# Two graph layers on one core: place 0's last strip in two pieces behind place 1's row sums, the last panel units in halves, other places in the order of loads

## Chip, core and metric

One core of a Trainium2 chip runs the whole program. The metric is device time in microseconds (us), the median of several executions; the profile is one further execution.

## What is computed

The input is a feature matrix x of 4096 x 128 and an adjacency matrix adj of 4096 x 4096 in float32 (64 MiB). Both layers multiply by the same matrix:

```python
d = adj.sum(axis=1) ** -0.5                        # layer 1: degrees
h = relu(layernorm(x))
x = x + ((adj * d[:, None] * d[None, :]) @ h) @ W.T
h = relu(layernorm(x))                             # layer 2
node = h @ W1                                      # 4096 x 16
z = einsum('nk,nkf->nf', node, einsum('nc,kcf->nkf', h, W2))
x = x + relu(adj @ z + node @ b)
```

The second layer can't begin before the first is done, since its layer norm works on the rows that the first has updated. In the first layer a feature row can't be scaled before its degree is known, and a degree is a sum over a whole row of adj.

## The kernel before

The matrix is cut into 8 groups of 512 rows. The first layer takes them in an order of "places": place 0 is group 7, place p is group p - 1. A step k is one tile of 128 rows, so place p holds the steps 4p to 4p + 3. TensorE holds the scaled features of the step (`feat`) and multiplies them with seven chunks of 512 columns of the transposed matrix, which it adds up in seven PSUM banks; an eighth chunk is done later. Each of these matmuls is float32 and stands in the trace as two instructions, so a step is 14 of them.

The chunks of a step come from two kinds of buffers. A `strip` is what step k reads to the right of its own place (and at later places some at the left), a slice of 128 rows, held in a ring of 22 slots of 512 columns. A panel unit is a block of 512 x 512 (1 MiB) in one of 13 `slots`. The panel of place q is the near part of its column: the units (q, q) to (q + 3, q), at most four.

The degrees of place 0 come from ScalarE, which sums four natural (not transposed) rows. Those of place q > 0 come from three parts: VectorE has added up the strips of the earlier places in `part` (`add_strip`, line 711); it adds the panel units of place q in `near` as they land and then the part of `part` (`column_sum`, line 722); and for q = 1 to 3 ScalarE sums a far part of the natural rows. TensorE then sums `col_sum` over its 128 partitions with four matmuls of one column (`row_sums`, line 921). VectorE and ScalarE turn the result into coefficients (`degrees`, line 740) and ScalarE scales four tiles of x (`features`), and only then the first step of place q can be multiplied. In short: panel landed, column sum, row sums, coefficients, features, step 4q.

All large loads go through one queue, in the order in which SyncE issues them; SyncE waits in order too. `load_strip` waits until the ring slots are free: `s_step` counts multiplied steps and `s_strip_added` added strips. Worked out from the ring's rule, which is the same before and after, strip 6 waits for step 3 to be multiplied, strip 7 for step 4, strip 11 for step 7, strip 15 for step 10. The loads around the change are, before, far part 1, panel 1, strips 4 to 6, far part 2 (after ScalarE has summed far part 1), strip 7, panel 2, strips 8 to 11, far part 3, panel 3, strips 12 to 15; panel 4 waits for step 11 to be multiplied.

Where TensorE stands in line for the row sums is written out in its loop: up to place 3 behind the last step of the place before, from place 4 on behind the second chunk of that step:

```python
if k % G == G - 1 and k // G + 1 > E and c == 1:   # line 950, G = 4, E = 3
    row_sums(k // G + 1)
...
if k % G == G - 1 and k // G + 1 <= E:             # line 954
    row_sums(k // G + 1)
```

Behind the 28 steps the first layer is finished (line 1049 and on), and the second follows: the mixing products with W2, and then eight chunks in which each matrix unit is split into a high and a low part.

Of the kernel before, what the change touches and what calls it, by code (L numbers as in the profile page):

```python
# [60 lines left out]
def two_graph_layers(nc, x_in, adj, adj_t, w_t, w1, w2, b, out):  # L61
# [13 lines left out]
    NM = NC - 1  # L75
    LATE = (E + 2) * G
    assert F == P and NC == 8 and NU == 8 and G == UJ

    with ExitStack() as ctx:
# [102 lines left out]
        s_far = [sem(f"far_landed{i}") for i in range(3)]  # L182
        s_panel = [[sem(f"panel_landed{h}{i}") for i in range(E + 1)] for h in range(2)]
        s_ring = [sem(f"strip_landed{i}") for i in range(RS)]
        s_unit = [sem(f"unit_landed{i}") for i in range(NU)]
# [64 lines left out]
        def strip_runs(k):  # L250

            p = k // G
            if p == NM:
                return []
            runs = [(0, p - E - 1)] if p > E + 1 else []
            return runs + ([(p, NM)] if p < NM else [])
# [36 lines left out]
        def ring_landed(k):  # L293
            return 16 * sum(len(strip_runs(j)) for j in range(k % RS, k + 1, RS))

# [17 lines left out]
        def _(sp):  # L313
# [6 lines left out]
            def load_strip(k):  # L320
                used = ring_after(k)
                if used > 0:
                    sp.wait_ge(s_step, used)
                    sp.wait_ge(s_strip_added, min(used, G * NM))
                slot, a = strip_base(k), tile_of(k) * P
                for c, d in strip_runs(k):
                    sp.dma_start(strips[:, slot:slot + d - c, :], adj_t[a:a + P, c * CH:d * CH])\
                        .then_inc(s_ring[k % RS], 16)
                    slot += d - c

            def load_far(q):
# [6 lines left out]
            def load_panel(q):  # L338
                c = group_at(q) * CH
                for i, p in enumerate(panel_places(q)):  # L340
                    sp.dma_start(slots[:, UNIT_SLOT[p, q], :].rearrange("p (j i) -> p j i", j=UJ),  # L341
                                 adj_u[group_at(p)][:, :, c:c + CH]).then_inc(s_panel[q % 2][i], 16)

# [317 lines left out]
        def _(dve):  # L661
# [49 lines left out]
            def add_strip(k):  # L711
                p = k // G
                dve.wait_ge(s_ring[k % RS], ring_landed(k))
                if k > 0:
                    dve.wait_ge(s_strip_added, k)
                dst = part[:, p * CH:NM * CH]
                if k == 0:
                    nc.vector.tensor_copy(dst, strip_ahead(k)).then_inc(s_strip_added, 1)
                else:
                    nc.vector.tensor_tensor(dst, dst, strip_ahead(k), ALU.add).then_inc(s_strip_added, 1)  # L720

            def column_sum(q):

                first = True
                for i, p in enumerate(panel_places(q)):
                    held = slots[:, UNIT_SLOT[p, q], :]
                    dve.wait_ge(s_panel[q % 2][i], panel_landed(q, i))
                    low, high = held[:, 0:2 * CH], held[:, 2 * CH:4 * CH]
                    if first:
# [4 lines left out]
                    first = False  # L734
                then(nc.vector.tensor_tensor(near[:, 0:CH], near[:, 0:CH], near[:, CH:2 * CH], ALU.add), v)
                dve.wait_ge(s_strip_added, q * G)
                nc.vector.tensor_tensor(col_sum[:, :], near[:, 0:CH], part[:, (q - 1) * CH:q * CH],
                                        ALU.add).then_inc(s_colsum, 1)
# [20 lines left out]
            for k in range(G):  # L759
                first_degree(k)  # L760
                add_strip(k)
                if k == 1:
                    stats_x(1)
                    scales_x(1)
# [153 lines left out]
        def _(pe):  # L918
# [25 lines left out]

            for k in range(NM * G):
                pe.wait_ge(s_feat, k + 1)
                pe.wait_ge(s_ring[k % RS], ring_landed(k))
                for c in range(NM):
# [175 lines left out]
```

## Time and profile before

| what | us |
|---|---|
| median of three runs (605.14 to 605.33) | 605.19 |
| time of the profiled execution | 606.84 |
| its span on the core | 605.1 |
| TensorE busy in the span | 544.7 (90%) |
| first layer's 28 steps end | about 238 |

The span is what the trace covers; the profiled execution's own time is 1.7 us longer. TensorE is busy for 90% of the span, and the page's slices show that most of what is missing lies in the first fifth, where the matrix arrives. A trace row gives the start, the duration, engine and line, output and input, and in brackets how long the engine idled before it and what ended that. `PEclk` is the granted TensorE clock: 1.00 is 2.4 GHz, 0.50 is 1.2 GHz.

### The profile page before, as it was taken

The numbers are of one execution on the slowest core, as the hardware profiler recorded it, in microseconds if no ns is written. First come the engines' busy times: TensorE is split into PE (matmuls) and PEld (weight loads), VectorE is DVE, ScalarE is ACT, GpSimd is POOL, SyncE is SP. The second block draws the span as 40 slices with busy tenths as digits, with TensorE's granted clock in tenths as the row PEclk, the third lists the DMA queues.
The fourth block names the chain that finished last, engine by engine and source line by source line (L and its number), as shares of the span: only waits on it lengthen the run. The fifth ranks groups of instructions, "written<-read, shape, count | busy, mean of one in ns | idle before, by whom it ended". The sixth has DMA issues, their size and how long they took to land.

```text
span 605.1 us, 6464 instructions
## 1 busy us (share of the span) xinstructions
PE 544.7 (90%) x1952; PEld 348.4 (58%) x1952; DVE 414.0 (68%) x750; ACT 277.4 (46%) x489; POOL 100.0 (17%) x115
## 2 busy tenths in 40 slices
PE   0954396989999999999999999898999999999997
PEld 0321242444444444557777777676787787777875
DVE  2545767959694314237678888869777877877875
ACT  4254120200101011225667668777666666666663
POOL 0000000000000000004455656789000000000000
PEclk9978599898999999999999999999999999999999
DMA  8999989999396686810000000007999999999931
GB/s 352 399 425 398 420 299 413 391 371 381 132 345 201 216 292 219 312 62 1 1 2 1 1 1 1 2 1 227 357 356 358 385 345 376 359 356 381 359 134 35
DMA packets 62044, 146.19 MB, mean 242 GB/s; under 512 B 2480, under 2 KB 8768, under 8 KB 59456
## 3 DMA queue, kind: packets, MB, share of 16 engines
q1 hardware_dynamic: 56944, 142.61, 63.8%
q10 hardware_dynamic: 5072, 3.23, 1.8%
q8 instruction: 14, 0.23, 0.1%
q14 instruction: 14, 0.11, 0.1%
HBM read 143.74 MB, written 2.10 MB: 241 GB/s over the span
## 4 chain that ended last, share of the span: by engine, by line
PE 75%; DVE 8%; DMA 8%; SPq 5%; ACT 2%; issue 2%; DVEq 0%; ACTq 0%
PE ps L949 22%; PE ps L1013 18%; PE ps L1019 10%; DMA slots<-adj_t 5%; SPq L341 4%; PE ps L1049 4%; PE ps L998 4%; PE ps L941 4%; PE ps L943 4%; PE ps L942 4%; DMA slots<-adj 3%; DVE accs L842 2%; DVE adj_lo L852 1%; PE ps L1005 1%; PE ps L936 1%
## 5 line engine op out<-in xcount | busy, mean ns | idle before, releaser
L852 DVE TENSOR_TENSOR adj_lo<-units,adj_hi 128x2048 fp32r<-128x2048 f32 x64 | 149.1, 2333 | 37.0 <-ACT adj_hi L576 37.0
L576 ACT ACTIVATE adj_hi<-units 128x2048 fp32r<-128x2048 f32 x64 | 122.8, 1922 | 61.8 <-PE ps L1019 61.8
L949 PE MATMUL ps<-strips,feat 128*128 128x512 f32 x248 | 117.5, 620 | 24.1 <-ACT feat L478 24.1
L1013 PE MATMUL ps<-adj_hi,mixed_hi 128*128 128x512 f32 x256 | 101.4, 396 | 1.2 <-ACT adj_hi L576 1.2
L949 PEld LDWEIGHTS ps<-strips,feat 128*128 128x128 f32 x248 | 49.7, 202 | 89.3 <-issue 77.3
L1013 PE MATMUL ps<-adj_hi,mixed_lo 128*128 128x512 f32 x256 | 99.9, 390 | 0.0
L430 POOL TENSOR_TENSOR accs<-accs,prods 128x512 f32<-128x512 f32 x32 | 45.4, 1418 | 318.0 <-DVE accs L842 317.7
L565 ACT ACTIVATE prods<-ps,node 128x128 f32<-128x128 f32 x256 | 69.7, 385 | 33.1 <-PE ps L943 25.6
L949 PE MATMUL ps<-slots,feat 128*128 128x512 f32 x144 | 72.2, 637 | 7.5 <-ACT feat L478 7.5
L1019 PE MATMUL ps<-adj_lo,mixed_hi 128*128 128x512 f32 x256 | 70.8, 398 | 1.3 <-DVE adj_lo L852 1.3
L720 DVE TENSOR_TENSOR part<-part,strips 128x3072 f32<-128x3072 f32 (+6 forms) x27 | 60.3, 2232 | 12.6 <-DMA strips<-adj_t 11.0
L503 ACT ACTIVATE root<-rows,zero 128x4 f32<-128x4 f32 x7 | 2.1, 297 | 123.2 <-DVE rows L747 75.2
L1013 PEld LDWEIGHTS ps<-adj_hi,mixed_hi 128*128 128x128 f32 x256 | 48.1, 188 | 17.4 <-issue 6.1
L941 PE MATMUL ps<-w_hi,h_hi 128*128 128x512 f32 x128 | 53.9, 421 | 3.9 <-DVE accs L842 3.9
L1019 PEld LDWEIGHTS ps<-adj_lo,mixed_hi 128*128 128x128 f32 x256 | 45.6, 188 | 16.4 <-DVE adj_lo L852 7.5
L1013 PEld LDWEIGHTS ps<-adj_hi,mixed_lo 128*128 128x128 f32 x256 | 48.1, 188 | 9.7
L949 PEld LDWEIGHTS ps<-slots,feat 128*128 128x128 f32 x144 | 28.3, 201 | 40.5 <-issue 32.5
L842 DVE SCALAR_TENSOR_TENSOR accs<-ps,node,prods 128x128 f32<-128x128 f32 x128 | 36.0, 344 | 22.0 <-PE ps L943 12.5
L943 PE MATMUL ps<-w_hi,h_lo 128*128 128x512 f32 x128 | 50.2, 392 | 0.0
L942 PE MATMUL ps<-w_lo,h_hi 128*128 128x512 f32 x128 | 50.0, 391 | 0.0
L842 DVE SCALAR_TENSOR_TENSOR accs<-ps,node,accs 128x128 f32<-128x128 f32 x128 | 35.8, 343 | 0.4
L941 PEld LDWEIGHTS ps<-w_hi,h_hi 128*128 128x128 f32 x128 | 24.1, 188 | 11.9 <-DVE accs L842 6.0
(103 smaller groups left out, 520.9 us busy)
## 6 DMA issues: line engine op xcount, KB each, us to landing
units<-adj_t SPq DMA_DIRECT2D x64, 1024.0 KB, 7.0
slots<-adj_t SPq DMA_DIRECT2D x25, 1024.0 KB, 13.1
slots<-adj SPq DMA_DIRECT2D x5, 2048.0 KB, 18.0
strips<-adj_t SPq DMA_DIRECT2D x4, 1792.0 KB, 16.8
strips<-adj_t SPq DMA_DIRECT2D x4, 1536.0 KB, 16.0
strips<-adj_t SPq DMA_DIRECT2D x4, 1280.0 KB, 14.5
strips<-adj_t SPq DMA_DIRECT2D x4, 1024.0 KB, 9.5
strips<-adj_t SPq DMA_DIRECT2D x8, 512.0 KB, 4.3
```

Source lines behind the costliest of these rows:

```text
L430: step.inc(nc.gpsimd.tensor_tensor(a, a, p[:, CH:2 * CH], ALU.add))
L565: ins = nc.scalar.activation(prods[:, t, k * F:(k + 1) * F], mix_bank(q, t)[:, kk * F:(kk + 1) * F], ACT.Copy, scale=node[:, par, t * K + ...
L576: nc.scalar.activation(adj_hi[u % 2][:, :], unit[u], ACT.Copy).then_inc(s_hi, 1)
L720: nc.vector.tensor_tensor(dst, dst, strip_ahead(k), ALU.add).then_inc(s_strip_added, 1)
L842: ins = nc.vector.scalar_tensor_tensor(out=acc, in0=mix_bank(q, t)[:, kk * F:(kk + 1) * F], scalar=node[:, par, t * K + k:t * K + k + 1], ...
L852: nc.vector.tensor_tensor(adj_lo[u % 2][:, :], unit[u], adj_hi[u % 2][:, :].bitcast(F32), ALU.subtract).then_inc(s_lo, 1)
L941: nc.tensor.matmul(dst, lh, rh, start=first, stop=False)
L942: nc.tensor.matmul(dst, lh, rl, start=False, stop=False)
L943: return nc.tensor.matmul(dst, ll, rh, start=False, stop=last)
L949: ins = nc.tensor.matmul(total[c][:, :], feat[:, k, :], chunk_of(k, c), start=k == 0, stop=False)
L1013: nc.tensor.matmul(out_bank[h][:, :], m, adj_hi[u % 2][:, j * CH:(j + 1) * CH], start=False, stop=False)
L1019: ins = nc.tensor.matmul(out_bank[h][:, :], tile(mixed_hi, u * UJ + j), adj_lo[u % 2][:, j * CH:(j + 1) * CH], start=False, stop=(u == NU ...
```

## The change

Five edits, all in the first layer. Place 0's last strip (step 3, `SPLIT`) comes in two pieces: chunk 0 at its old position in the queue, the six others behind panel 1. TensorE does the row sums of place 1 ahead of step 3 rather than behind it. VectorE adds the first piece at once and the others behind the coefficients of place 1. For the places 1 to 3 the last panel unit comes in two halves, and `column_sum` adds the lower half, folds, adds `part`, and then the upper half. The row sums of place 3 move from behind step 11 to behind its fourth chunk; and far part 2 is issued ahead of strip 6 rather than behind it.

```diff
-            load_strips(G, 2 * G - 1)
+            load_rest_of_split()
+            load_strips(G, 2 * G - 2)
             sp.wait_ge(s_natsum, 2 * G)
             load_far(2)
-            load_strip(2 * G - 1)
+            load_strips(2 * G - 2, 2 * G)
             load_panel(2)
...
+            def load_rest_of_split():
+                slot, a = strip_base(SPLIT), tile_of(SPLIT) * P
+                sp.dma_start(strips[:, slot + 1:slot + NM, :], adj_t[a:a + P, CH:NM * CH])\
+                    .then_inc(s_ring[SPLIT % RS], 16)
...
+                    if q <= E and i == E:
+                        sp.dma_start(unit_[:, 0:2, :],
+                                     adj_u[group_at(p)][:, 0:2, c:c + CH]).then_inc(s_panel_half[q % 2], 16)
+                        sp.dma_start(unit_[:, 2:UJ, :],
+                                     adj_u[group_at(p)][:, 2:UJ, c:c + CH]).then_inc(s_panel[q % 2][i], 16)
...
+                    if halves and i == E:
+                        dve.wait_ge(s_panel_half[q % 2], 16 * ((q + 1) // 2))
+                        then(nc.vector.tensor_tensor(near[:, :], near[:, :], low, ALU.add), v)
+                        fold()
+                        dve.wait_ge(s_strip_added, q * G if q > 1 else SPLIT)
+                        then(nc.vector.tensor_tensor(near0, near0, part[:, (q - 1) * CH:q * CH], ALU.add), v)
+                        dve.wait_ge(s_panel[q % 2][i], panel_landed(q, i))
+                        then(nc.vector.tensor_tensor(near1, high[:, 0:CH], high[:, CH:2 * CH], ALU.add), v)
+                        nc.vector.tensor_tensor(col_sum[:, :], near0, near1, ALU.add).then_inc(s_colsum, 1)
+                        return
...
             for q in range(1, NC):
                 column_sum(q)
                 degrees(q)
+                if q == 1:
+                    add_strip(SPLIT)
...
             for k in range(NM * G):
+
+                if k == SPLIT:
+                    row_sums(1)
                 pe.wait_ge(s_feat, k + 1)
                 pe.wait_ge(s_ring[k % RS], ring_landed(k))
+                if k == SPLIT:
+                    pe.wait_ge(s_first_piece, 16)
+                ahead = k // G + 1
                 for c in range(NM):
                     ins = nc.tensor.matmul(total[c][:, :], feat[:, k, :], chunk_of(k, c), start=k == 0, stop=False)
-                    if k % G == G - 1 and k // G + 1 > E and c == 1:
-                        row_sums(k // G + 1)
+                    if k % G == G - 1 and ahead > 2 and c == (3 if ahead == E else 1):
+                        row_sums(ahead)
                 ins.then_inc(s_step, 1)
-
-                if k % G == G - 1 and k // G + 1 <= E:
-                    row_sums(k // G + 1)
+                if k % G == G - 1 and ahead == 2:
+                    row_sums(ahead)
```

How the rows move. On SyncE's queue, around panel 1 and far part 2 (the loads of `strips` are strips, those of `slots` from `adj` far parts, those of `slots` from `adj_t` panel units), before:

```order
L327 DMA strips<-adj_t 128x3584 [waits strip_added,step_multiplied]
L334 DMA slots<-adj 128x4x1536
L341 DMA slots<-adj_t 128x4x512 x4
L327 DMA strips<-adj_t 128x3072 [waits strip_added,step_multiplied] x3
L334 DMA slots<-adj 128x4x1024 [waits natural_part_summed]
L327 DMA strips<-adj_t 128x3072 [waits strip_added,step_multiplied]
L341 DMA slots<-adj_t 128x4x512 x4
```

And now:

```order
L338 DMA strips<-adj_t 128x512 [waits strip_added,step_multiplied]
L349 DMA slots<-adj 128x4x1536
L364 DMA slots<-adj_t 128x4x512 x3
L359 DMA slots<-adj_t 128x2x512
L361 DMA slots<-adj_t 128x2x512
L343 DMA strips<-adj_t 128x3072
L335 DMA strips<-adj_t 128x3072 [waits strip_added,step_multiplied] x2
L349 DMA slots<-adj 128x4x1024 [waits natural_part_summed]
L335 DMA strips<-adj_t 128x3072 [waits strip_added,step_multiplied] x2
```

Six of strip 3's seven chunks have moved behind panel 1, the panel's last unit is two loads, and strip 6 stands behind far part 2.

On TensorE, from the start to step 4 (`col_sum` marks the row sums of place 1, `slots` the first chunk of step 4), before:

```order
L949 MATMUL ps<-strips,feat 128x512 x28
L924 MATMUL ps<-ones,col_sum 128x1 x4
L949 MATMUL ps<-slots,feat 128x512
L949 MATMUL ps<-strips,feat 128x512 x6
L949 MATMUL ps<-slots,feat 128x512
```

And now:

```order
L1004 MATMUL ps<-strips,feat 128x512 x21
L973 MATMUL ps<-ones,col_sum 128x1 x4
L1004 MATMUL ps<-strips,feat 128x512 x7
L1004 MATMUL ps<-slots,feat 128x512
L1004 MATMUL ps<-strips,feat 128x512 x6
```

The seven matmuls of step 3 have moved from ahead of the row sums to behind them.

On TensorE at the end of place 2, step 11 and the row sums of place 3 (two chunks of step 11 come from `slots`, five from `strips`), before:

```order
L949 MATMUL ps<-slots,feat 128x512 x2
L949 MATMUL ps<-strips,feat 128x512 x5
L924 MATMUL ps<-ones,col_sum 128x1 x4
L949 MATMUL ps<-slots,feat 128x512 x3
L949 MATMUL ps<-strips,feat 128x512 x4
```

And now:

```order
L1004 MATMUL ps<-slots,feat 128x512 x2
L1004 MATMUL ps<-strips,feat 128x512 x2
L973 MATMUL ps<-ones,col_sum 128x1 x4
L1004 MATMUL ps<-strips,feat 128x512 x3
L1004 MATMUL ps<-slots,feat 128x512 x3
```

Three matmuls of step 11 now stand between the row sums and step 12.

## Rows read from the trace of the kernel before

**Rows 1.** The page, busy time of each engine

```profile
PE 544.7 (90%) x1952; PEld 348.4 (58%) x1952; DVE 414.0 (68%) x750; ACT 277.4 (46%) x489; POOL 100.0 (17%) x115
```

**Rows 2.** Waits of TensorE, 0 to 270 us: total, times, longest

```profile
PE ps L949 <- ACT feat L478: 31.7, 7, 15.1
PE ps L924 <- DVE col_sum L737: 18.1, 2, 14.6
```

**Rows 3.** Timeline of TensorE, places 0 to 4: start, duration, instruction, idle before

```profile
37.68 8.56 PE L949 MATMUL ps<-strips,feat 128*128 128x512 f32 x14 [7.22 <-ACT feat L478]
46.85 6.28 PE L949 MATMUL ps<-strips,feat 128*128 128x512 f32 x14 [0.61 <-ACT feat L478]
67.72 1.86 PE L924 MATMUL ps<-ones,col_sum 128*128 128x1 f32 x8 [14.59 <-DVE col_sum L737]
72.09 2.08 PE L949 MATMUL ps<-slots,feat 128*128 128x512 f32 x2 [2.51 <-ACT feat L478]
...
80.35 1.02 PE L949 MATMUL ps<-slots,feat 128*128 128x512 f32 x2
...
102.00 1.05 PE L924 MATMUL ps<-ones,col_sum 128*128 128x1 f32 x8 [3.46 <-DVE col_sum L737]
...
127.89 4.46 PE L949 MATMUL ps<-strips,feat 128*128 128x512 f32 x10
132.18 0.95 PE L924 MATMUL ps<-ones,col_sum 128*128 128x1 f32 x8
135.64 5.49 PE L949 MATMUL ps<-slots,feat 128*128 128x512 f32 x6 [2.52 <-ACT feat L478]
...
144.55 2.74 PE L949 MATMUL ps<-slots,feat 128*128 128x512 f32 x6
...
158.28 0.95 PE L924 MATMUL ps<-ones,col_sum 128*128 128x1 f32 x8
```

**Rows 4.** Timeline of ScalarE: fourth natural row and far part 1, as they land

```profile
40.99 3.62 ACT L484 ACTIVATE slots<-slots 128x4096 f32<-128x4096 f32 x1 [3.37 <-DMA slots<-adj]
...
52.83 1.48 ACT L500 ACTIVATE slots<-slots 128x1536 f32<-128x1536 f32 x1 [5.83 <-DMA slots<-adj]
```

**Rows 5.** Timeline of VectorE: panel 1, strip 7, column sums of places 3 and 4

```profile
61.03 1.23 DVE L732 TENSOR_TENSOR near<-near,slots 128x1024 f32<-128x1024 f32 x1 [0.23 <-DMA slots<-adj_t]
...
63.73 1.22 DVE L732 TENSOR_TENSOR near<-near,slots 128x1024 f32<-128x1024 f32 x1 [0.21 <-DMA slots<-adj_t]
64.98 1.23 DVE L733 TENSOR_TENSOR near<-near,slots 128x1024 f32<-128x1024 f32 x1
66.24 0.69 DVE L735 TENSOR_TENSOR near<-near 128x512 f32<-128x512 f32 x1
66.97 0.69 DVE L737 TENSOR_TENSOR col_sum<-near,part 128x512 f32<-128x512 f32 x1
...
87.14 3.36 DVE L720 TENSOR_TENSOR part<-part,strips 128x3072 f32<-128x3072 f32 x1 [5.43 <-DMA strips<-adj_t]
...
127.16 0.69 DVE L737 TENSOR_TENSOR col_sum<-near,part 128x512 f32<-128x512 f32 x1
...
153.91 0.69 DVE L737 TENSOR_TENSOR col_sum<-near,part 128x512 f32<-128x512 f32 x1
```

**Rows 6.** Timeline of SyncE's queue: issues of strip 7 and of panel 4

```profile
80.55 0.33 SPq L327 DMA_DIRECT2D strips<-adj_t  x1
...
132.42 2.65 SPq L341 DMA_DIRECT2D slots<-adj_t  x4
```

**Rows 7.** Windows of 1 us: engines' busy time (instructions), granted clock, DMA share, GB/s

```profile
76.00:77.00 1.00, 1.00 (x3) 0.28 (x3) 1.00 (x1) 0.00 (x0) 0.00 (x0) 0.78 1.01 401
...
80.00:81.00 1.00, 1.00 (x4) 0.49 (x3) 1.00 (x1) 1.00 (x3) 0.00 (x0) 1.00 0.00 0
...
134.00:135.00 1.00, 0.00 (x0) 0.00 (x0) 0.83 (x7) 0.00 (x0) 0.00 (x0) 0.73 0.73 150
...
159.00:160.00 1.00, 1.00 (x5) 0.56 (x5) 0.34 (x2) 0.30 (x1) 0.00 (x0) 1.00 0.00 0
```

More of the change, by code:

```diff
@@ L183, in two_graph_layers @@
         s_panel = [[sem(f"panel_landed{h}{i}") for i in range(E + 1)] for h in range(2)]
+        s_panel_half = [sem(f"panel_half_landed{h}") for h in range(2)]
+        s_first_piece = sem("strip_piece_landed")
         s_ring = [sem(f"strip_landed{i}") for i in range(RS)]
@@ L254, in strip_runs @@
                 return []
+            if k == SPLIT:
+                return [(0, 1), (1, NM)]
             runs = [(0, p - E - 1)] if p > E + 1 else []
@@ L293, in ring_landed @@
         def ring_landed(k):
-            return 16 * sum(len(strip_runs(j)) for j in range(k % RS, k + 1, RS))
+            return 16 * sum(len(strip_runs(j)) - (j == SPLIT) for j in range(k % RS, k + 1, RS))
         def panel_landed(q, i):
@@ L716, in add_strip @@
                 dst = part[:, p * CH:NM * CH]
-                if k == 0:
+                if k == SPLIT:
+                    nc.vector.tensor_tensor(part[:, CH:NM * CH], part[:, CH:NM * CH], strip_ahead(k)[:, CH:NM * CH],
+                                            ALU.add).then_inc(s_strip_added, 1)
+                elif k == 0:
                     nc.vector.tensor_copy(dst, strip_ahead(k)).then_inc(s_strip_added, 1)
@@ L720, in add_strip, with add_first_piece, fold @@
                     nc.vector.tensor_tensor(dst, dst, strip_ahead(k), ALU.add).then_inc(s_strip_added, 1)
+            def add_first_piece():
+                dve.wait_ge(s_first_piece, 16)
+                dve.wait_ge(s_strip_added, SPLIT)
+                then(nc.vector.tensor_tensor(part[:, 0:CH], part[:, 0:CH], strip_ahead(SPLIT)[:, 0:CH], ALU.add), v)
             def column_sum(q):
-                first = True
+                near0, near1 = near[:, 0:CH], near[:, CH:2 * CH]
+                def fold():
+                    then(nc.vector.tensor_tensor(near0, near0, near1, ALU.add), v)
+                halves = q <= E
                 for i, p in enumerate(panel_places(q)):
                     held = slots[:, UNIT_SLOT[p, q], :]
+                    low, high = held[:, 0:2 * CH], held[:, 2 * CH:4 * CH]
+                    if halves and i == E:
[8 more added lines that the diff above has]
+                        return
                     dve.wait_ge(s_panel[q % 2][i], panel_landed(q, i))
-                    low, high = held[:, 0:2 * CH], held[:, 2 * CH:4 * CH]
-                    if first:
+                    if i == 0:
                         then(nc.vector.tensor_tensor(near[:, :], low, high, ALU.add), v)
@@ L733, in column_sum @@
                         then(nc.vector.tensor_tensor(near[:, :], near[:, :], high, ALU.add), v)
-                    first = False
-                then(nc.vector.tensor_tensor(near[:, 0:CH], near[:, 0:CH], near[:, CH:2 * CH], ALU.add), v)
+                fold()
                 dve.wait_ge(s_strip_added, q * G)
-                nc.vector.tensor_tensor(col_sum[:, :], near[:, 0:CH], part[:, (q - 1) * CH:q * CH],
+                nc.vector.tensor_tensor(col_sum[:, :], near0, part[:, (q - 1) * CH:q * CH],
                                         ALU.add).then_inc(s_colsum, 1)
@@ L760, in _ @@
                 first_degree(k)
-                add_strip(k)
+                if k == SPLIT:
+                    add_first_piece()
+                else:
+                    add_strip(k)
                 if k == 1:
```

15 lines of the change are left out of this document (11 added, 4 removed).

## Prediction

> **What bounds the kernel now.** I read the page first, then the waits of TensorE, its timeline, and last the engines and transfers that it waits for. TensorE is busy for 544.7 of 605.1 us [rows 1], so a gain must come out of its idle time or out of time at its lower clock. In the first 270 us it waits 31.7 us for features and 18.1 us for two column sums [rows 2], all of it before 136 us. The timeline shows where [rows 3]. Step 3 runs from 46.85 to 53.13; then TensorE idles 14.59 us for the column sum of place 1, does its row sums, idles 2.51 us for the features, and runs step 4 from 72.09 to 80.35 (8.26 us). Place 2 has the same shape: 3.46 us of idle time before the row sums at 102.00, and an equal wait for features behind them. At place 3 the row sums (132.18) wait for nothing, but behind them there are again 2.52 us of idle time, and step 12 takes from 135.64 to 144.55, 8.91 us. From there nothing waits: the 16 matmuls between 144.55 and the row sums of place 4 at 158.28 take 0.858 us each, 6.01 us a step.
>
> The long steps are a matter of the clock. In the idle time at place 3 the granted clock leaves 2.4 GHz for 1.2 (a mean of 0.73 from 134 to 135 us); at place 4, where matmuls fill the time behind the row sums, it is 1.00 throughout [rows 7]. So an idle gap of 2.5 us at place 3 costs 2.5 us and, behind it, 8.91 - 6.01 = 2.90 us.
>
> What ends the waits at places 1 and 2 are transfers. The panel units of place 1 land 2.70 us apart (61.03, 63.73), with VectorE waiting for each [rows 5]. The queue is idle in one place only: no byte moves from 80 to 81 us [rows 7], until strip 7 is issued at 80.55 [rows 6], as step 4 ends at 80.35. It lands at 87.14 [rows 5], 6.6 us later, and panel 2 and all behind it follow.
>
> **Place 1: the moved strip.** 128 x 3072 x 4 B = 1.573 MB leave the queue ahead of panel 1. The fourth natural row lands at 40.99 and far part 1 at 52.83 [rows 4]; between them lie strip 3 and far part 1, 4.98 MB in 11.84 us, 0.421 MB/us. So the panel lands 3.7 us earlier (4.05 by the pace of its units, 1.049 MB in 2.70 us).
>
> Halves cost or give nearly nothing. Now 3.93 us pass from the landing of the last unit (63.73) to the end of `col_sum` (66.97 + 0.69) [rows 5]. After the change VectorE still has two additions of 1.25 us on the third unit, which landed 2.70 us ahead, so it is free 0.2 us before the last half lands; then 1.26 (lower half), three operations of 0.73 and one of 0.69 make 4.14 us, an end at +3.93. One wide addition became two narrow ones, so the early half buys nothing while VectorE is the one behind. An extra transfer costs between nothing and 2.70 - 1.049/0.421 = 0.21 us, if all that makes units slower than far parts were a cost of each transfer; I take 0.1 for the half at panel 1, and the same at panel 2.
>
> So the row sums of place 1 begin at 67.72 - 3.7 + 0.1 = 64.1. What they save is mostly spent again: step 3 now follows them. The remaining six chunks lie behind the panel in the queue and land about 60.1 + 3.7 = 63.8, before the row sums end at 66.0. TensorE comes out of some 18 us of idle time, so step 3 starts at the lower clock. A step behind idle time took 8.56 (step 2), 8.26 (step 4), 8.91 (step 12) [rows 3]; if the row sums ahead of it count toward the clock's return, 7.3; I take 8.0. Features of place 1 are ready 2.5 us after the row sums, under step 3, so step 4 follows with 6.0 us. It ends at 64.1 + 1.86 + 8.0 + 6.0 = 80.0, against 80.35.
>
> **Place 2: who waits for that.** Strip 6 is now held until step 3 is done, near 74.0. Far part 2 stands ahead of it, and with as many bytes ahead less 1.573 MB it would end 3.7 us earlier than before, near 75, so the queue idles for little. Strip 6 lands at 74.0 + 6.6 = 80.6, long before step 6. Strip 7 waits for step 4 as before, at 80.0 rather than 80.35, and panel 2, queued behind it on SyncE, goes with it. VectorE's addition of strip 3, some 3.4 us [rows 5], lies under step 3. Panel 2 thus lands 0.4 us earlier, 0.3 with its halved unit: place 2 gains **0.3 us**, between -0.6 (step 3 at 8.9) and 1.2 (at 7.3, no cost for the halves). The idle time and the slow step at place 2 stay: its row sums stand where they stood. Strips 8 to 11, far part 3 and panel 3 follow in one stream and shift alike.
>
> **Place 3: the moved row sums.** In the old clock the fourth chunk of step 11 ends at 127.89 + 2 x 0.86 = 129.60. The column sum of place 3 is ready at 127.85 [rows 5], 1.75 us before. The row sums start there instead of at 132.18. From their start to the first matmul of step 12 there lay 3.46 us; they themselves (0.95) and three matmuls (2.57) fill 3.52 us. So step 12 starts at 133.12 without a gap, at the full clock, and step 13 at 139.13 rather than 144.55: **5.42 us**, of which 2.52 are the wait and 2.90 the clock.
>
> **Place 4: what is late next.** VectorE took 22.42 us from the row sums of place 3 (132.18) to the column sum of place 4 (154.60) without waiting for TensorE between [rows 3, 5], and its chain starts with the row sums. TensorE will take 3.52 + 18.03 + 1.72 = 23.27 us to its next row sums. The slack shrinks from 3.7 to 0.85 us, and still no wait. Panel 4 is issued as step 11 ends, which is about the same time as now (132.42) [rows 6], since step 11 has the row sums inside it. By strip 7's 6.6 us for the first 1.573 MB and the units' pace for the rest, its 4.19 MB land 13.4 us after, at 146.0. VectorE gets to its last unit 22.42 - 3.96 = 18.5 us after row sums at 129.3, at 147.7. From here everything hangs on steps and shifts as a whole; the second layer is unchanged.
>
> **Sum.** 0.3 + 5.4 = 5.7 us. The profiled execution would go from a span of 605.1 to 599.4 and from 606.84 to 601.1; against the median of 605.19, **599.4 us**. By the bounds of step 3 and the halves this case itself spans 598.5 to 600.3.
>
> **Rivals.**
> *The clock falls at place 3 all the same.* If VectorE or ScalarE answer later than now, or the column sum comes more than 1.75 us late, TensorE idles between step 11 and 12 and step 12 keeps its 2.90 us: 602.3. Against it, place 4's row sums leave the clock at 1.00 [rows 7] with the same chain behind them, and there five chunks cover it rather than three; the cover here exceeds the chain by only 0.06 us, but a gap of tenths is far from the 2.5 us of now.
>
> *Each extra transfer costs its full latency.* Strip 7, alone in the queue, took 6.6 us, 2.85 more than its bytes at 0.421 MB/us. If each half cost that in the stream ahead of the column sums of places 1 and 2, 5.7 us would go: 605.1, no change. Against it, units in a stream land 2.70 us apart, 0.21 above their bytes [rows 5]. The Trainium skill ("DMA: Bandwidth & Descriptors", section "Bandwidth") speaks against the change in the same direction: it advises to batch transfers to 1 MiB or more, and halves are under that. By the 2.0 us of fixed cost that the same page ("Anatomy of one DMA") fits for one transfer, two halves on the path would cost an estimated 4 us, which gives 603.4. In this trace the pace of the units speaks against such a cost for queued transfers.
>
> *The chain to strip 7 gets longer instead of shorter.* It now holds step 3 between the row sums of place 1 and strip 7's issue, and all of panel 2 is behind it. Each us that steps 3 and 4 take above 14.0 together comes off one for one; slower than before begins at 19.7, slower by 0.2% at 20.9. If both ran at 1.2 GHz throughout (12 us each), strip 7 would be 10 us later than forecast: 609.4. Against it: at place 1 the clock rose at 76.3 [rows 7], 4.2 us after step 4 began, and step 12's loss of 2.90 us means some 6 us at half clock.
>
> *The change does not do what it says:* place 1 gains nothing at all, and only the row sums of place 3 count: 599.8, inside the first case.
>
> **Chances.** The forecast case 0.82; the clock at place 3 0.10; transfers 0.03; the longer chain 0.03; an early strip 7 beyond my bound 0.02. The range from 598.0 to 602.4 takes in the bounds of the first case and reaches to the second. This kernel's runs tell about 0.2%, 1.2 us. Faster by more than that has the first, second and last cases, 0.93; no change 0.03; slower 0.04.
>
> **What would show it.** Row sums of place 1 near 64.1 and step 3 directly behind, 7.3 to 8.9 us long; strip 7 issued near 80; a wait of about 3.4 us still ahead of place 2's row sums and a slow step 8; row sums of place 3 near 129.3 and step 12 at 6.0 us with the clock at 1.00; no wait for the column sum of place 4. I am wrong if step 12 is still long, if strip 7 moves by more than 1 us, or if TensorE waits at place 4.

## Result: 0.4% faster where 0.95% was forecast

| | before | changed |
|---|---|---|
| median, us | 606.0 (603.04 to 608.72, 16 runs) | 603.85 (602.51 to 605.08, 16 runs) |
| ratio, 95% interval | | 0.9962 (0.9944 to 0.998) |
| span of the profiled execution | 605.1 | 602.1 |
| its mean granted clock | 0.966 of 2.4 GHz | 0.966 |

The changed kernel is faster by 2.2 us, and the forecast of 5.7 us is wrong. In the one pair of profiled executions the span falls by 3.0 us. The busy times on the page are those of [rows 1] to within a few us, so this is again a matter of waits and of the clock:

```profile
PE 543.0 (90%) x1952; PEld 348.9 (58%) x1952; DVE 414.4 (69%) x754; ACT 277.5 (46%) x489; POOL 100.0 (17%) x115
```

TensorE's waits in the first 270 us of the changed kernel (total, times, longest). Against [rows 2] the features cost 4.9 us less and the column sums 4.0 us more:

```profile
PE ps L1004 <- ACT feat L500: 26.8, 4, 15.7
PE ps L973 <- DVE col_sum L771: 22.1, 2, 17.4
```

TensorE's timeline of the changed kernel, at the places of [rows 3] (start, duration, instruction, idle time before):

```profile
64.24 1.87 PE L973 MATMUL ps<-ones,col_sum 128*128 128x1 f32 x8 [17.38 <-DVE col_sum L771]
65.97 8.33 PE L1004 MATMUL ps<-strips,feat 128*128 128x512 f32 x14
...
80.14 1.02 PE L1004 MATMUL ps<-slots,feat 128*128 128x512 f32 x2
...
103.06 1.87 PE L973 MATMUL ps<-ones,col_sum 128*128 128x1 f32 x8 [4.73 <-DVE col_sum L771]
...
115.36 1.88 PE L1004 MATMUL ps<-slots,feat 128*128 128x512 f32 x4
...
130.81 0.95 PE L973 MATMUL ps<-ones,col_sum 128*128 128x1 f32 x8
131.62 2.82 PE L1004 MATMUL ps<-strips,feat 128*128 128x512 f32 x6
134.28 2.83 PE L1004 MATMUL ps<-slots,feat 128*128 128x512 f32 x6
...
140.38 2.74 PE L1004 MATMUL ps<-slots,feat 128*128 128x512 f32 x6
...
154.12 0.95 PE L973 MATMUL ps<-ones,col_sum 128*128 128x1 f32 x8
```

And the start of step 9 in the kernel before:

```profile
114.15 1.88 PE L949 MATMUL ps<-slots,feat 128*128 128x512 f32 x4
```

Place 1 went as forecast: row sums at 64.24 (64.1 was said), step 3 behind them in 8.3 us (8.0), and step 4's end, which is the start of step 5, at 80.14 (80.0). Place 3 too: from the start of step 9 to that of step 13 it takes 25.02 us (115.36 to 140.38), against 30.40 before, from 114.15 to 144.55 [rows 3]. These are 5.38 us; 5.42 was said. But between them place 2's row sums come at 103.06, 1.06 later than in [rows 3] rather than 0.3 earlier, behind a longer wait; step 9 is then 1.21 us late. The last 1.2 us are lost in the second layer, where the forecast had "unchanged". From the start of its first product in three parts (`ps<-h_hi,w_hi`) to the start of TensorE's last matmul it takes 333.71 us, against 332.55. There TensorE waits 2.33 us for VectorE's sums, and the clock falls a moment later. TensorE's timeline of the changed kernel first, then 1-us windows (busy time of PE, PEld, DVE, ACT and POOL with instructions, granted clock, DMA share, GB/s):

```profile
379.69 0.50 PE L990 MATMUL ps<-w_hi,h_hi 128*128 128x512 f32 x1 [2.33 <-DVE accs L891]
```

```profile
380.00:381.00 1.00, 1.00 (x5) 0.84 (x4) 0.98 (x5) 0.00 (x0) 1.00 (x1) 0.88 0.00 0
381.00:382.00 1.00, 1.00 (x4) 0.72 (x3) 0.81 (x4) 0.17 (x1) 0.84 (x3) 0.50 0.00 0
384.00:385.00 1.00, 1.00 (x6) 0.76 (x5) 0.59 (x3) 0.18 (x1) 0.92 (x2) 0.91 0.00 0
```

Before, the same wait is there, and behind it the matmuls keep the high clock (TensorE's timeline, then a window):

```profile
384.33 0.50 PE L941 MATMUL ps<-w_hi,h_hi 128*128 128x512 f32 x1 [2.37 <-DVE accs L842]
```

```profile
386.00:387.00 1.00, 1.00 (x6) 0.80 (x6) 0.46 (x2) 0.89 (x4) 0.92 (x2) 1.00 0.00 0
```

The sum over the two profiles is 5.38 - 1.21 - 1.16 = 3.01 us, which is the difference of the spans. The fall itself costs more than the 1.16 us: four of the kernels below are built on the change and keep the high clock behind the same wait, and they take 332.08 to 332.12 us over this stretch. So the fall is worth 1.6 us, and the change gains 0.5 us there that nothing had forecast (TensorE's waits for VectorE's sums in the second layer add up to 3.3 us, against 3.9 before).

**What ends the wait at place 2.** VectorE's additions show where the time goes. Before, strip 7 is added at 87.14 [rows 5], and 5.46 us later begins the addition of panel 2's second unit (VectorE's timeline of before):

```profile
92.60 1.22 DVE L732 TENSOR_TENSOR near<-near,slots 128x1024 f32<-128x1024 f32 x1 [0.97 <-DMA slots<-adj_t]
```

In the changed kernel:

```profile
86.87 3.36 DVE L745 TENSOR_TENSOR part<-part,strips 128x3072 f32<-128x3072 f32 x1 [2.44 <-DMA strips<-adj_t]
...
93.64 1.23 DVE L777 TENSOR_TENSOR near<-near,slots 128x1024 f32<-128x1024 f32 x1 [2.28 <-DMA slots<-adj_t]
```

Strip 7 is 0.27 us early, as forecast, and the unit comes 6.77 us behind it: 1.3 us are lost between two transfers of one queue; the first unit, which lies between them, is on time. What comes in between is a transfer of the program itself. The page of before lists two queues that load instructions (packets, MB, share of 16 engines):

```profile
q8 instruction: 14, 0.23, 0.1%
q14 instruction: 14, 0.11, 0.1%
```

The pieces of q8 are 16 KB each. I take them for TensorE's, since more instructions of TensorE move them (below), while q14 has a load near 80 us in every run. The transfers of the stretch from 90 to 92 us of the changed kernel, and of 78 to 82 before (packets, MB, share of 16 engines):

```profile
q8 instruction: 1, 0.02, 3.4%
```

```profile
q8 instruction: 1, 0.02, 1.5%
```

The first load of q8 begins at 90.8 in the changed kernel, in the middle of panel 2, and at 79.9 before, where the queue had run dry between 80 and 81 us [rows 7] (a window counts a transfer where it starts). It occupies one of the 16 DMA engines for 1.1 us (3.4% of their 2 us). Each unit is spread over all sixteen and counts as landed with the last part. By the trace's records of these ends, fifteen parts of the second unit are there at 92.21 in the changed kernel and the last one only at 93.55, 2.0 us behind the first; before, all sixteen came within 0.87 us. The Trainium skill ("DMA: Bandwidth & Descriptors", section "Queues, rings and completion order") says that each DMA engine takes turns between the queues that have work for it, a packet at a time. The order of events agrees with that; the experiments decide whether it costs the time.

### The profile page after: what moved, and what is told of

It reads as the page before. It is cut to its first block, busy times and chain, and to the rows that moved or that the text cites. A ratio compares the mean times of both kernels' runs of the same rounds, so it can differ in the third digit from the quotient of the medians.

```text
span 602.1 us, 6477 instructions
## 1 busy us (share of the span) xinstructions
PE 543.0 (90%) x1952; PEld 348.9 (58%) x1952; DVE 414.4 (69%) x754; ACT 277.5 (46%) x489; POOL 100.0 (17%) x115
## 4 chain that ended last, share of the span: by engine, by line
PE 74%; DVE 10%; DMA 8%; SPq 3%; ACT 2%; issue 2%; DVEq 0%; ACTq 0%
PE ps L1004 23%; PE ps L1067 18%; PE ps L1073 10%; DMA slots<-adj_t 6%; PE ps L1103 4%; PE ps L1052 4%; PE ps L990 4%; PE ps L992 3%; PE ps L991 3%; DMA slots<-adj 3%; DVE accs L891 3%; SPq L364 2%; DVE adj_lo L901 1%; PE ps L1059 1%; PE ps L973 1%
## 5 line engine op out<-in xcount | busy, mean ns | idle before, releaser
L1004 PEld LDWEIGHTS ps<-strips,feat 128*128 128x128 f32 x248 | 49.2, 201 | 87.0 <-issue 76.3
L1004 PE MATMUL ps<-slots,feat 128*128 128x512 f32 x144 | 68.5, 609 | 2.5 <-ACT feat L500 2.5
L745 DVE TENSOR_TENSOR part<-part,strips 128x3072 f32<-128x3072 f32 (+6 forms) x26 | 56.4, 2168 | 12.5 <-DMA strips<-adj_t 10.8
```

## Experiments

My theory: (a) place 2 is late because the instruction load falls into its transfers; (b) place 3's move is worth 2.5 us in every execution, and its 2.90 us of clock only where the clock fell before; (c) the 1.2 us in the second layer come from the wait of 2.33 us, which stands in group 6 of its eight. The rivals: place 2 is late by the halves or the longer chain to strip 7; the place-3 term holds whole and something unseen costs time; the fall in the second layer is independent of the wait.

**The changed kernel again** (no edit).

> The changed kernel once more, unaltered. Theory (fetch): one of the 16 DMA engines is held up by a 16 KB instruction load in the middle of panel 2, and with it every unit from the second on lands some 1.3 us later; the load hangs on the place in TensorE's program, so it is there again: second unit of panel 2 added near 93.6, row sums of place 2 near 103.1, step 12 at 6.0 us. Rival (chance): the lag of panel 2 is a matter of the one execution, and row sums of place 2 come at 101.7 this time. The fall of the clock in the second layer near 381 us (1.2 us) is taken to be a matter of phase under either and may be absent; time between 601 and 605.

603.87 us (603.12 to 605.16, 12 runs), ratio 0.9971 (0.9949 to 0.9993). The result stands. The second unit was expected late again, but in this execution the load begins at 86.6, while strip 7 is under way, and now strip 7 is the transfer that comes late: it is added at 89.02, 8.01 us behind step 4 (81.01) rather than 6.7, and the second unit follows it by 5.49 as it should. The row sums of place 2 are as late as in the first execution, 22.92 us behind step 4. So the load's place in the program doesn't fix its time: the same instructions ran up to here, and it began 10.6 us behind step 4 the first time and 5.6 now.

```profile
89.02 3.36 DVE L745 TENSOR_TENSOR part<-part,strips 128x3072 f32<-128x3072 f32 x1 [4.07 <-DMA strips<-adj_t]
...
94.51 1.22 DVE L777 TENSOR_TENSOR near<-near,slots 128x1024 f32<-128x1024 f32 x1 [1.00 <-DMA slots<-adj_t]
```

**The kernel before, once more** (no edit).

> The kernel before, unaltered, for a second profile of it. The forecast took the clock's loss of 2.90 us at place 3 from one execution. Theory (phase): the clock falls behind the 2.5 us gap at place 3 in a part of the executions alone, as the times of this kernel spread over 5.8 us with mean granted clocks from 0.961 to 0.974; an execution near 603.5 us has step 12 near 6.0 us, one near 608.5 has it near 9. Rival: step 12 takes 8.9 us in every execution, and the spread lies elsewhere.

603.13 us, span 601.3. TensorE's timeline at place 3:

```profile
134.63 2.84 PE L949 MATMUL ps<-slots,feat 128*128 128x512 f32 x6 [2.52 <-ACT feat L478]
137.31 3.60 PE L949 MATMUL ps<-strips,feat 128*128 128x512 f32 x8
140.75 2.74 PE L949 MATMUL ps<-slots,feat 128*128 128x512 f32 x6
```

The same idle 2.52 us stand ahead of step 12, and it takes 6.12 us, not 8.91: the clock did not fall. So the 2.90 us belong to a part of the executions. The times of the kernel before say so as well: of the 34 runs beside the first experiments, 11 lie between 603.1 and 604.0 with a mean clock of 0.971 to 0.974, the rest between 604.9 and 608.9 with 0.961 to 0.969.

**Place 3's row sums alone, in the kernel before.**

```diff
-                    if k % G == G - 1 and k // G + 1 > E and c == 1:
+                    if k % G == G - 1 and k // G + 1 > 2 and c == (3 if k // G + 1 == E else 1):
...
-                if k % G == G - 1 and k // G + 1 <= E:
+                if k % G == G - 1 and k // G + 1 < E:
```

> The kernel before with one edit alone: row sums of place 3 behind the fourth chunk of step 11. Forecast's term for place 3: 5.4 us, span near 599.7, row sums of place 2 unmoved at 102.0, step 12 at 6.0 us; time 0.9% below before. Theory (fetch) agrees, as the load falls into the idle queue near 80 us as before. Rival (the end gives it back): what is gained by place 3 is partly lost later, as in the changed kernel, where 4.2 us at the end of the first layer were 3.0 at the end; then 601 to 602.

603.8 us (602.41 to 604.9, 12 runs), 0.9972 (0.9951 to 0.9993): as much as the whole change. From step 9 to step 13 it takes 25.03 us. Its clock falls in the second layer, at 381.7.

**The change without it:** place 3's row sums back behind step 11.

```diff
-                    if k % G == G - 1 and ahead > 2 and c == (3 if ahead == E else 1):
+                    if k % G == G - 1 and ahead > E and c == 1:
...
-                if k % G == G - 1 and ahead == 2:
+                if k % G == G - 1 and 2 <= ahead <= E:
```

> The changed kernel with the row sums of place 3 put back behind step 11; split strip, halves and order of loads stay. Forecast: 0.3 us faster than before. Theory (fetch): row sums of place 2 near 103.1, place 3 with its gap and slow step; 1.2 us slower than before, span near 606.3. Rival (the place 1 edits are worth something to the median even if not in the profile): equal to before or faster.

605.75 us (604.9 to 607.99, 12 runs), 1.0009 (0.9985 to 1.0032): the rest of the change gives nothing that the times can show. The interval holds both the forecast's 0.3 us gained and the theory's 1.2 us lost, so it is the trace that speaks here. Its step 4 ends at 79.61, 0.74 earlier than before, and the row sums of place 2 come at 102.53, 0.53 later; the load begins at 90.2. Step 12 takes 7.81 us (136.07 to 143.88), so the clock cost 1.80 us this time.

**Thirteen one-column products ahead of the first step.** They run while TensorE waits for its first data; nobody reads their result. They only add instructions, and so move the point at which the next piece of the program is fetched.

```diff
+    FILL = 13
...
+            for _ in range(FILL):
+                nc.tensor.matmul(psrow[:, 0:1], ident[:, :], ones[:, 0:1], start=True, stop=True)
             for k in range(NM * G):
```

> The changed kernel with 13 one-column matmuls into a bank that is not yet used, ahead of the first step (52 more instructions of TensorE, 1.5 us in its idle time at the start): its program reaches the instruction load some 1.8 steps earlier. Theory (fetch): the load now falls near 70 to 80 us, ahead of strip 7, into or before a gap of the queue; panel 2 lands 1.3 us earlier, row sums of place 2 near 101.8 instead of 103.1, and the kernel is 1.2 us faster than the changed one, span near 600.8. Rival (halves): the lag comes from the two halves and the extra transfers; row sums stay at 103.1 and the time is that of the changed kernel.

601.2 us (600.43 to 603.35, 11 runs), 0.9925 (0.99 to 0.9949). The load begins at 71.3 (the row is of 70 to 73 us), and VectorE's rows have the old distance, 5.50 us:

```profile
q8 instruction: 1, 0.02, 2.3%
```

```profile
86.31 3.36 DVE L746 TENSOR_TENSOR part<-part,strips 128x3072 f32<-128x3072 f32 x1 [2.37 <-DMA strips<-adj_t]
...
91.81 1.23 DVE L778 TENSOR_TENSOR near<-near,slots 128x1024 f32<-128x1024 f32 x1 [1.01 <-DMA slots<-adj_t]
```

Row sums of place 2 at 101.22, 21.44 us behind step 4 (79.78). In the profiled execution the clock does not fall in the second layer, and its span is 599.1. Of the 2.9 us below the changed kernel's 602.1, 1.3 are there at step 9 (114.06 against 115.36), and 1.6 come from the second layer; so not all of the gain is the load's delay.

**The same products at another place,** right ahead of the row sums of place 2.

```diff
                 if k % G == G - 1 and ahead == 2:
+                    for _ in range(FILL):
+                        nc.tensor.matmul(psrow[:, 0:1], ident[:, :], ones[:, 0:1], start=True, stop=True)
                     row_sums(ahead)
```

> The changed kernel with the same 13 one-column products as in the run that put them ahead of the first step, but now right ahead of the row sums of place 2, where TensorE stands idle for 4.73 us anyway. If those products helped by moving TensorE's instruction load (90.8 us in the changed kernel, 71.3 us with the products in front) out of panel 2's landing, they cannot do it from here: from the end of step 4 to the row sums of place 2 it stays at about 22.9 us (80.1 to 103.1), and the time at 603.9 (603.2 to 604.8). If they helped by themselves, as products that keep the engine awake or as a small shift, it is 21.5 us and about 601.5.

603.95 us (602.6 to 604.97, 12 runs), 0.996 (0.9938 to 0.9983): no gain. The load begins at 91.7, step 4 ends at 81.09, and the row sums of place 2 come at 103.98, 22.89 us behind it. So it isn't the products, but where they put the load. The clock stays up in the second layer of this profile as well, which leaves place 2 and step 3 to tell the two apart: of the 2.7 us between the spans (601.9 and 599.1), 1.45 are lost at place 2, and 1.3 by a longer step 3 (9.33 against 7.93).

**Whole units with the thirteen products.** The last panel units in one piece and the old order of the column sum.

```diff
-                    if q <= E and i == E:
+                    if q <= 0 and i == E:
...
-                halves = q <= E
+                halves = False
...
```

> The kernel with the 13 early matmuls (fill13), but with whole last panel units at places 1 to 3 and the column sum as before. Forecast: halves buy nothing, so the time of fill13, 601.2 us, within 0.3; row sums of place 1 at 64.2 and of place 2 at 101.2, within 0.2 us. Rival (halves cost): row sums of places 1 and 2 each 0.2 us or more earlier and the kernel faster. Rival (halves help): each up to 1.1 us later and the kernel slower by 1 us or more.

602.7 us (600.76 to 603.14, 8 runs), 0.9938 (0.9907 to 0.9968), against 601.2 (0.99 to 0.9949) with halves; the time expected is missed. Row sums of place 1 at 63.99, 0.28 before those with halves (64.27); step 3 takes 8.66 us, 0.7 longer, step 4 ends at 80.22, place 2 is 21.75 behind it. The intervals overlap, so whether halves are worth anything stays open; that they cost place 2 its 1.3 us is excluded by the run with the thirteen alone, which has them and the old distance.

**Nine products in the second layer, behind the wait** (on the kernel with place 3's row sums alone, right behind the first tile's products of group 6).

> The kernel before with the row sums of place 3 behind the fourth chunk of step 11, and nine matmuls of 512 columns into an unused bank in the second layer, in the 2.4 us in which TensorE waits for VectorE near 380 us. Theory (the end gives it back): with the row sums moved the clock falls behind that gap in most executions, at 1.2 us; with the gap filled it does not, and the kernel takes 602.6 us against 603.8 with the row sums alone. Rival (the place 3 term itself is smaller than 5.4 us in most executions): no fall, but the time stays within 0.5 us of 603.8.

605.75 us (604.27 to 607.22, 12 runs), 0.9999 (0.9973 to 1.0025). This one missed its aim: the wait is ahead of the fourth of these products, not behind it, so the nine stood behind the gap, the clock fell all the same (380.5), and they only added work.

**Nine products inside the wait,** on the changed kernel, ahead of the fourth product.

```diff
+                    if isinstance(g, int) and g == NC - 2 and t == 0 and q == 3:
+                        for _ in range(9):
+                            nc.tensor.matmul(ps[5][:, :], w2_hi[:, 0:P], w2_hi[:, 0:CH], start=True, stop=True)
                     back = 2 if q == 2 else 1
```

> The changed kernel with nine 512-column products whose result nobody reads put into TensorE's 2.33 us wait for VectorE in group 6 of the second layer (377.4 to 379.7), ahead of the fourth product of its first tile; their output goes to a bank that is free there. If the clock's fall at 380.8 follows from this wait and costs 1.2 us, the fall is gone and the time is about 602.7 (602.2 to 603.3). If the fall has nothing to do with the wait, it stays and the time is 603.9 or a little more.

601.85 us (601.14 to 603.25, 12 runs), 0.9931 (0.9908 to 0.9954). The fall is gone; the second layer takes 331.92 us instead of 333.71. Place 2 is as late as ever (103.12, 23.09 behind step 4): here the load, in 84 to 87 us, begins at 84.9, under strip 7, and strip 7 comes 8.19 us behind step 4 (80.03).

```profile
q8 instruction: 1, 0.02, 1.9%
```

```profile
88.22 3.36 DVE L745 TENSOR_TENSOR part<-part,strips 128x3072 f32<-128x3072 f32 x1 [4.37 <-DMA strips<-adj_t]
...
93.71 1.23 DVE L777 TENSOR_TENSOR near<-near,slots 128x1024 f32<-128x1024 f32 x1 [1.00 <-DMA slots<-adj_t]
```

**The same nine on the kernel with place 3's row sums alone.**

> The kernel before with the row sums of place 3 alone moved (603.8 in its own run) and the nine products in the wait of group 6, this time inside the gap and not behind it. If that part of the change gave 2.5 us of wait and a mean 1 to 2 us of clock, and lost 1.2 us again by the fall in the second layer, the time is about 602.6 (602.0 to 603.2) and the clock stays up from 112 us on. If the second layer's fall does not decide anything, 603.8.

601.86 us (600.57 to 603.22, 10 runs), 0.9937 (0.9911 to 0.9964): 1.9 us below the run without them. The second layer takes 332.54 us, not 334.11.

**Both kinds of products on the changed kernel.**

> The changed kernel with the 13 one-column products ahead of the first step (601.2 in its own run, with no fall of the clock in the second layer of the profiled execution) and the nine products in the wait of group 6. If the fall comes in a part of that kernel's executions (its times go from 600.4 to 603.35), the median goes to about 600.8 and the slowest times come down; if it never came there, 601.2 as before. Were the nine products a cost of their own, 2 us more: 603.2.

602.21 us (600.69 to 603.21, 12 runs), 0.9933 (0.9908 to 0.9958): no better than the thirteen alone. Its profiled execution has the load at 71.3, no fall in the second layer (332.16 us), but a step 3 of 9.18 us against 7.93. Why its median is above that of the thirteen alone (601.2) I can't say; the intervals overlap.

**TensorE kept busy at places 1 and 2:** eight one-column products in front, five 512-column ones ahead of the row sums of place 1, six ahead of those of place 2, which move behind chunk 3 of step 7, and the nine of the first attempt.

> The changed kernel with TensorE kept busy in its waits: 8 one-column matmuls at the start, 5 matmuls of 512 columns ahead of the row sums of place 1 (once the third unit has landed), 6 ahead of those of place 2, which now stand behind the fourth chunk of step 7, and nine in the gap of the second layer; all into an unused bank. Theory (clock and the chain to strip 7): step 3 takes 6.0 us instead of 8.3, strip 7 is issued near 77.3 and row sums of place 2 come near 98.5, at the full clock; step 8 takes 6.0; row sums of place 3 wait for the stream near 124.5; span near 594, time near 596 with little spread. Rival (the stream of transfers bounds place 2): step 3 is short but row sums of place 2 stay near 101, and the kernel gains 1 us or less on fill13.

605.82 us (604.4 to 609.92, 12 runs), 0.9995 (0.997 to 1.0019), 10 us above the theory. Step 3 takes 6.1 us and step 4 ends at 77.35, but the row sums of place 3 wait 3.30 us, since strip 11 waits for step 7, which now has place 2's row sums inside it and ends near 107.

**The same at place 1 alone,** the other places as in the change.

```diff
+    FILL = 8
...
+            def keep_busy(n, a):
+                for _ in range(n):
+                    nc.tensor.matmul(ps[5][:, a:CH], feat[:, 0, :],
+                                     feat[:, 0:G, :].rearrange("p t f -> p (t f)")[:, a:CH], start=True, stop=True)
...
+            for _ in range(FILL):
+                nc.tensor.matmul(psrow[:, 0:1], ident[:, :], ones[:, 0:1], start=True, stop=True)
             for k in range(NM * G):
 
                 if k == SPLIT:
+                    pe.wait_ge(s_feat, G)
+                    pe.wait_ge(s_panel[1][2], panel_landed(1, 2))
+                    keep_busy(5, 0)
                     row_sums(1)
```

> The changed kernel with eight one-column products ahead of the first step and five 512-column products, whose result nobody reads, right ahead of the row sums of place 1. Step 3 then runs at the high clock, 6.1 us, and step 4 ends near 77.4 instead of 80.1. If each us of steps 3 and 4 comes off place 2 one for one (the forecast's step), its row sums start 21.45 us later, at 98.9, and the time falls to about 598.8. If the queue has no more to give, because strip 6 and far part 2 ahead of strip 7 take their time whatever TensorE does, its row sums start near 100.2, 22.9 us behind step 4, and the time is about 600.2 (599.8 to 601.5).

599.52 us (598.07 to 600.53, 6 runs), 0.9895 (0.986 to 0.993). Step 4 ends at 77.21, and the row sums of place 2 start at 100.40, 23.2 us behind it, with the load at 70.9, ahead of strips 6 and 7. TensorE's timeline:

```profile
65.11 6.25 PE L1015 MATMUL ps<-strips,feat 128*128 128x512 f32 x14
...
77.21 1.02 PE L1015 MATMUL ps<-slots,feat 128*128 128x512 f32 x2
...
100.40 1.87 PE L974 MATMUL ps<-ones,col_sum 128*128 128x1 f32 x8 [5.01 <-DVE col_sum L772]
```

Against the run with thirteen products step 4 ends 2.57 us earlier and place 2 starts only 0.82 earlier. So it doesn't come off one for one here: strip 7 is added 8.29 us behind step 4 (85.50). The queue has hardly any time without bytes left ahead of it (1-us window):

```profile
79.00:80.00 1.00, 1.00 (x4) 0.49 (x3) 0.00 (x0) 1.00 (x3) 0.00 (x0) 1.00 0.65 233
```

And the load is not without effect there. By the records of the ends, the last part of far part 2, under which it falls, comes 1.62 us behind the first, and that of strip 6 1.61; at strip 7 it is 2.45, and so it stays over panel 2. With the thirteen products alone these are 1.69, 0.93 and 0.64: there the lag is made up before strip 7. Why it grows from 1.61 to 2.45 here isn't known: no load of q8 falls in between, and the one of q14 (at 78.5) stands in the next run too (78.6), where the lag doesn't grow.

**And with the nine products inside the wait.**

> The same with the nine products in the wait of group 6 of the second layer. The first layer goes as in the run without them: row sums of place 2 at 98.9 by the one theory, at 100.2 by the other. The clock does not fall in the second layer, which takes 332.1 us from its first mixing product to its last one; so 598.8 or 600.2, with a narrower spread of the times than without them.

598.99 us (597.99 to 599.61, 6 runs), 0.9893 (0.9859 to 0.9927), the fastest of all and 1.1% below the kernel before. Its place 2 starts at 99.36, 22.09 behind step 4 (77.27), between the two expectations. The first layer is that of the run above, but strip 7 is added 1.05 us earlier (84.45), its last part 1.48 us behind the first and not 2.45. In both runs no fall shows in the second layer.

The time from step 4's end to the row sums of place 2, over all profiled executions in which the row sums of place 1 have no products ahead of them:

| first load of TensorE's instructions begins at | kernels | us |
|---|---|---|
| 71.0 to 71.3 | thirteen in front; whole units; both kinds | 21.44, 21.75, 21.83 |
| 79.1 to 80.4 | before (2), place 3 alone (3) | 21.45 to 21.65 |
| 84.9 to 91.7 | changed, again, without place 3, products later, nine inside | 22.89 to 23.09 |

Step 9 starts at 113.15 to 115.59 us in the five executions of the second row and at 114.59 to 116.80 in the five of the third, 1.4 us later in the mean.

## Why the prediction was wrong

**The step that failed first is the term of place 2, 0.3 us gained.** It said that panel 2, queued behind strip 7, goes with it. Strip 7 did as forecast in the profiled execution and panel 2 did not: the instruction load fell between its units, held back one part of sixteen and cost 1.3 us, and place 2 with what follows it came 1.21 us late. I had read the queue that the kernel fills and not the one that loads the program, though a row of the page lists it. That the load is the cause is shown three ways: it delays whichever transfer it meets (strip 7 with the load at 84.9 and 86.6, the second unit at 90 to 92), thirteen products in front take it away, and the same products behind it don't. Why the change moves it from 79.9 to 90.8 was not tried. It moves with the number of TensorE's instructions, by far more than these take to run, and also by itself: in the five executions of the table's last row, which run the same instructions up to it, it begins 4.9 to 10.6 us behind step 4. The signs that the prediction named for being wrong (step 12 long, strip 7 off by more than 1 us, a wait at place 4) did not show in the profiled execution: they watched the steps that held.

**The clock term, 2.90 us, was real but given to every execution.** It came from one profile, and its size there was right (8.91 us against 6.12 where the clock stayed up). In the second profile of before it is 0.1 us, and there the change would be left with the wait: from step 9 to step 13 that profile takes 27.60 us, 2.58 more than the changed kernel. In the change without place 3's move it is 1.80. The median moves by a mean over these.

**"From here everything hangs on steps and shifts as a whole; the second layer is unchanged" failed by 1.2 us.** The second layer's work was unchanged, but TensorE's clock there was not: 1.6 us lost by it and 0.5 gained in the waits. Behind an equal wait it fell in the changed kernel, both times that it was profiled, and not before, both times. Filling the wait removes the fall and about 2 us of the median in two kernels, so the fall is caused by that wait. Why it strikes one kernel and not the other isn't settled: thirteen in front, thirteen later, whole units and place 1 alone show no fall in their profiled executions, though all four have the wait of 2.3 to 2.4 us.

What held in the profiled pair: the row sums of place 1, step 3 of 8.0 us within its bounds (in other executions it took up to 9.3), the end of step 4; place 3's 5.42 us; no wait at place 4. The rivals were not the cause either: step 12 kept the high clock, and the halves cost 0.28 us at place 1, in one execution each, against 0.1 taken. The Trainium skill ("DMA: Bandwidth & Descriptors", "Anatomy of one DMA") fits a fixed cost of 2.0 us to one transfer, measured on those that GpSimd issues, by which two halves would cost an estimated 4 us; between the queued transfers of this case no such cost shows. "The chain to strip 7 gets longer" did not happen: step 4 ended at 79.6 to 81.1 in the changed kernels, against 79.8 to 81.1 in those with the old order.

In sum: 5.7 us forecast; 1.5 lost at place 2, 1.2 in the second layer, which makes 3.0 in the profiled pair. The medians show 2.2: the profiled execution of before (606.84) lies 0.8 above its median, which holds executions in which the clock stayed up at place 3, and that of the changed kernel lies on its own. In the medians nearly all of the gain is place 3's row sums (603.8 with these alone), and the largest loss is the fall in the second layer (601.86 once its wait is filled).

Three slips in the working change nothing of this: by [rows 7] the clock rose at 76.4, not 76.3 (a share of 0.78 from 76 to 77 us); 605.19 less 5.7 is 599.5; and the chances of the first, second and last case add up to 0.94.

## What to carry to other kernels

Where a gain hangs on the landing of transfers, look also at the loads of the program's own instructions: an edit that adds or reorders instructions can move them, and one that fell into a packed queue cost more than a us here. A clock term read from one profile is a chance, not a size: look at the times' spread and a second profile before it goes into a sum. An idle gap that costs nothing today can cost the clock after an edit far away, and a few unread products inside the gap (not behind it) are a cheap cover.

## What the runs showed of the hardware

A load of 16 KB of instructions held back queued transfers by 1.3 to 1.5 us, more than the 0.9 to 1.1 us that it took, by delaying one of sixteen parts. That part stayed behind while the queue was packed: in the changed kernel the last part is 2.0 us behind the first at the second unit of panel 2 and at each of the four transfers behind it. Without products ahead of place 1 the same code ran step 3 in 7.8 to 9.3 us between executions and kernels, and the same 2.3 to 2.5 us of idle time were followed by the lower clock in some executions and not in others, at a price between nothing and 2.9 us.
